# LSTM scan with a residual: the scaled output gate of both groups made by GpSimd in place of VectorE

### What is the reference?

```python
def _L0_cond_ref(x, h0, Wx, Wh, b):
    xW = jnp.einsum('ntd,dg->ntg', x, Wx) + b
    def step(carry, xw_t):
        prev_h, prev_c = carry
        a = xw_t + prev_h @ Wh
        i = jax.nn.sigmoid(a[:, :Hdim])
        f = jax.nn.sigmoid(a[:, Hdim:2 * Hdim])
        o = jax.nn.sigmoid(a[:, 2 * Hdim:3 * Hdim])
        g = jnp.tanh(a[:, 3 * Hdim:])
        next_c = f * prev_c + i * g
        next_h = o * jnp.tanh(next_c)
        return ((next_h, next_c), next_h)
    c0 = jnp.zeros_like(h0)
    _, hs = jax.lax.scan(step, (h0, c0), jnp.swapaxes(xW, 0, 1))
    return jnp.swapaxes(hs, 0, 1)
x = x + _L0_cond_ref(x, cond_1024, L0_cond_Wx, L0_cond_Wh, L0_cond_b)
# x (16, 512, 512), cond_1024 (16, 512), Wx and Wh (512, 2048), b (2048,), all float32
```

### Which lines change?

The output gate of both groups moves from VectorE's program to GpSimd's, with the same operands and the same semaphores. GpSimd waits for ScalarE's tanh of the output gate (`o_ready`) and, when the scale changes with a chunk of 16 steps, for the new scale. In VectorE's order nothing else takes the two places; the operations behind them move up.

```diff
@@ in GpSimd's program @@
                 pool.wait_ge(turned_ready, NG * t + 1)
                 pool.tensor_tensor(o_preact[0][:], turned[0][:, 6:8, 0, :], turned[0][:, 6:8, 1, :], ALU.add)\
                     .then_inc(o_preact_ready[0], 1)
+                par = t % 2
+                following = (t + 1) // CHUNK % 2
+                if t + 1 < T and (t + 1) % CHUNK == 0 or t == 0:
+                    pool.wait_ge(x_scale_ready, (t + 1) // CHUNK + 1)
+                for n in range(NG):
+                    pool.wait_ge(o_ready, NG * t + n + 1)
+                    pool.tensor_scalar(o_gate[n][:], gates[par][n][:, 4, :], 1.0, scales[following][:, 1:2], ALU.add, ALU.mult)\
+                        .then_inc(h_parts_ready[n], 1)
@@ in VectorE's program @@
-                def output_gate(n):
-                    dve.wait_ge(o_ready, nth[n])
-                    dve.tensor_scalar(o_gate[n][:], gates[par][n][:, 4, :], 1.0, scales[following][:, 1:2], ALU.add, ALU.mult)\
-                        .then_inc(h_parts_ready[n], 1)
-
@@
                 add_three(1)
                 new_cell(0)
-                output_gate(0)
                 add_last(1)
                 gate_products(1)
                 high_of_h(0)
@@
                 new_cell(1)
                 full_h(0)
-                output_gate(1)
                 low_of_h(0)
                 high_of_h(1)
                 full_h(1)
```

### What did one profiled run look like?

The page is one execution under the profiler, slowest core; times in us unless marked ns, Lnnn a source line. Parts: engine busy times, 40 slices in busy tenths (PEclk is TensorE's granted clock), DMA queues, the critical chain, the costliest instruction groups (busy, mean ns, idle before and its releaser), DMA issues.

```text
span 1870.8 us, 104928 instructions
## 1 busy us (share of the span) xinstructions
PE 1691.8 (90%) x45116; PEld 1064.5 (57%) x45116; DVE 1766.2 (94%) x9739; ACT 1084.4 (58%) x3985; POOL 168.8 (9%) x536
## 2 busy tenths in 40 slices
PE   1899999999999999999999999999999999999997
PEld 0555555555555555555555555555555555555554
DVE  8999999999999999999999999999999999999998
ACT  4555555555555555555655555555655555556554
POOL 0000000000000000000000000000000000000000
PEclk9999999999999999999999999999999999999999
DMA  5000000000000000000000000000000000000000
GB/s 208 15 26 21 21 25 21 21 21 26 21 21 26 21 21 23 24 21 21 26 20 20 26 21 21 21 26 21 21 26 21 21 23 23 21 21 26 18 12 14
DMA packets 39058, 48.96 MB, mean 26 GB/s; under 512 B 4416, under 2 KB 36160, under 8 KB 38592
## 3 DMA queue, kind: packets, MB, share of 16 engines
q1 hardware_dynamic: 37152, 37.77, 6.4%
q10 hardware_dynamic: 1440, 4.49, 0.6%
HBM read 25.46 MB, written 16.78 MB: 23 GB/s over the span
## 4 chain that ended last, share of the span: by engine, by line
DVE 76%; PE 21%; issue 2%; DMA 1%; ACTq 0%; DVEq 0%
DVE turned L500 21%; PE acc L301 12%; DVE mailbox L504 12%; DVE products L513 10%; PE acc L307 8%; DVE o_gate L518 6%; DVE h_halves L529 4%; DVE gates L523 4%; DVE h_halves L538 4%; DVE h_feat L533 3%; DVE x_halves L483 3%; DVE out_ring L565 3%; DVE o_preact L508 3%; DVE x_tops L576 2%; DMA wh<-in_wh 1%
## 5 line engine op out<-in xcount | busy, mean ns | idle before, releaser
L301 PE MATMUL acc<-wh_low,h_halves 128*32 128x256 f16 x16384 | 719.6, 274 | 134.4 <-DVE h_halves L529 132.1
L307 PE MATMUL acc<-wh_high,h_halves 128*32 128x256 f16 x16384 | 724.9, 275 | 0.2
L250 ACT ACTIVATE gates<-mailbox 128x96 f32<-128x96 f32 x1024 | 256.3, 250 | 639.6 <-DVE mailbox L504 639.6
L293 PE MATMUL x_acc<-wx_high,x_halves 128*32 128x512 f16 x8192 | 621.0, 380 | 1.1 <-ACT x_acc L224 1.1
L301 PEld LDWEIGHTS acc<-wh_low,h_halves 128*32 128x32 f16 x16384 | 389.7, 96 | 395.0 <-DVE h_halves L529 381.8
L500 DVE STREAM_TRANSPOSE turned<-acc 128x256 f32<-128x256 f32 x1024 | 458.1, 447 | 58.0 <-PE acc L307 52.1
L307 PEld LDWEIGHTS acc<-wh_high,h_halves 128*32 128x32 f16 x16384 | 343.5, 96 | 132.4 <-DVE h_halves L538 6.8
L293 PE MATMUL x_acc<-wx_low,x_halves 128*32 128x512 f16 x4096 | 399.1, 379 | 0.0
L227 ACT ACTIVATE acc<-x_acc,step_mask 128x512 f32<-128x512 f32 x512 | 328.4, 642 | 3.9 <-PE x_acc L293 3.9
L184 POOL TENSOR_TENSOR o_preact<-turned 128x32 f32<-128x32 f32 x512 | 165.6, 323 | 1696.8 <-DVE turned L500 1696.8
L504 DVE TENSOR_TENSOR mailbox<-turned 128x96 f32<-128x96 f32 x1024 | 269.9, 264 | 17.6
(11 more groups left out here) (66 smaller groups left out, 534.8 us busy)
## 6 DMA issues: line engine op xcount, KB each, us to landing
out<-out_ring SPq DMA_DIRECT2D x128, 128.0 KB, 2.1
x_ring<-in_x SPq DMA_DIRECT2D x120, 128.0 KB, 2.9
wx<-in_wx ACTq DMA_DIRECT2D x4, 512.0 KB, 8.1
wx<-in_wx SPq DMA_DIRECT2D x4, 512.0 KB, 8.1
wh<-in_wh SPq DMA_DIRECT2D x4, 512.0 KB, 16.7
wh<-in_wh ACTq DMA_DIRECT2D x4, 512.0 KB, 17.0
x_ring<-in_x SPq DMA_DIRECT2D x2, 512.0 KB, 16.5
b_rows<-in_b ACTq DMA_DIRECT2D x1, 256.0 KB, 21.2
```

Of the source, the lines that this page charges most:

```text
L250: act.activation(gates[par][n][:, 1:4, :], preact[n].rearrange("p (g c) b -> p g (c b)", c=2), ACT.Tanh, scale=rescale[chunk % 2]).then_in ...
L293: last = pe.matmul(x_acc[pair % 2][32 * j:32 * j + 32], x_halves[:, pair % (CHUNK // 2), c, half], w[:, c].rearrange("p (n q) g -> p q n g ...
L301: pe.matmul(acc[par][32 * j:32 * j + 32, n, 0:GL], h_halves[1 - par][:, c, 0:2], w_low["wh"][:, c, n * Q + j], start=False, stop=False, sk ...
L307: last = pe.matmul(acc[par][32 * j:32 * j + 32, n, 0:GL], h_halves[1 - par][:, c, 1:3], w_high["wh"][:, c, n * Q + j], start=False, stop=c ...
```

### How fast was the old version?

| | before |
|---|---|
| time, median of 3 runs | 1871.62 us (1871.56 to 1872.72) |
| the profiled execution's own time | 1872.67 us |
| its span | 1870.8 us |
| TensorE busy | 1691.8 us (90%) |
| VectorE busy | 1766.2 us (94%), 9739 instructions |
| ScalarE busy | 1084.4 us (58%) |
| GpSimd busy | 168.8 us (9%), 536 instructions |
| the output gate on VectorE (L518) | 1024 times, mean 236 ns, 241.2 us |
| the sum for the output gate on GpSimd (L184) | 512 times, mean 323 ns, 165.6 us |
| chain that ended last | VectorE 76%, TensorE 21% |

### What was predicted before the run?

A step of about 3.54 us was taken as a loop of short dependent operations; GpSimd's second gate would delay group 1's high part of h by 0.03 us, times 512, 15 us, giving 1887 us, range 1859 to 1950.

### Did it help?

The kernel needs nearly the same time, 0.39% less.

The changed kernel takes 1864.35 us (median of 6 runs, 1864.18 to 1864.43) where the kernel before took 1871.5 us on the same chip: a ratio of 0.9961 (95% interval 0.9948 to 0.9973). It is faster by 0.4%, 7.15 us or 0.014 us a step. The spans of the two profiled executions differ by more, 1870.8 against 1862.2 us or 0.017 us a step, mostly because the profiled execution before took 1872.67 us, 1.2 us above the median.

What follows compares the result with a forecast made beforehand.

Steps and rivals of the forecast that it cites:

- The first freed slot buys nothing: Ahead of group 1's products on VectorE: no gain, since they start 0.03 us behind ScalarE's three gates.
- The gain is capped near 0.02 us a step by the tanh of the cell: Group 1's high part of h, released by the cell tanh, gains at most 0.02 us a step, 10 us in all.
- The way to the other side: GpSimd's second gate takes 0.3 us or less, ready before the cell tanh; 0.02 us a step won, 1861 us.
- GpSimd's gate comes last and makes the high part 0.03 us late: Second output gate with 0.36 us operation moves group 1's high part of h 0.03 us a step later, 15 us.
- The tanh of the output gate starts about 0.04 us earlier: Second output gate's tanh on ScalarE ends about 0.04 us before 902.09, because the last sum moves into the freed slot.
- the path that was in doubt: Second output gate's way through GpSimd to VectorE's high part: gate plus wake at 902.51 to 902.55, called a tie.
- The first output gate has over 0.3 us to spare: The first group's gate, made on GpSimd, is ready over 0.3 us before it is needed.
- Each 0.1 us that GpSimd is longer costs 51 us: Each 0.1 us added to GpSimd's operation adds 51 us to the kernel's time.

### Why the forecast of a slower kernel was wrong

The forecast was 1887 us, slower by 15 us; the kernel took 1864.35 us, faster by 7.

**The main cause of the outcome.** With the second group's output gate out of VectorE's order, the low part of h behind it starts 0.028 us earlier and the high part of group 1 0.018 us earlier in each step, and TensorE takes each part as it arrives. The gain is so small for two reasons. The low part can't start before VectorE's own full value of h is done (it now starts 0.035 us behind it), and the gate's place had filled most of that wait. And the high part then starts 0.033 us behind the end of ScalarE's tanh of the cell, which releases it; VectorE's order alone would have let it start an estimated 0.01 us earlier (it comes 0.134 us behind the low part's start now, 0.125 us before). The result is 0.014 us a step by the times, 7 us of 1871.5. GpSimd's longer operation costs nothing, since its gate is there 0.07 us before the cell's tanh ends.

With only the second group's gate on GpSimd the kernel took 1866.17 us, 0.9964 of the time before; with both gates 0.9961 and 0.9963; with only the first group's 1872.74 us, 0.9999. With the same GpSimd work but h made without waiting for it the ratio was 0.9955, the same within the intervals.

**"The first freed slot buys nothing": right.** Group 1's products wait for ScalarE's three gates, which end 0.03 us before the products start in both kernels. VectorE now idles 53.6 us in all in front of that operation, where it had 0.0 us.

**"The gain is capped near 0.02 us a step by the tanh of the cell": right.** The high part came 0.018 us earlier. It starts 0.050 us behind that tanh's end before and 0.033 us behind it after; with GpSimd's gate not waited for it is 0.033 us too. The way to the other side that the forecast named, the gate there before the cell's tanh and 1861 us, is what happened; it had a chance of only 0.28.

**"GpSimd's gate comes last and makes the high part 0.03 us late": wrong, and this was the step that failed.** The forecast summed 0.08 us of start, 0.36 us of operation and 0.06 us to wake VectorE, 0.50 us from the end of the output gate's tanh to the high part. In the changed kernel GpSimd's gate starts 0.10 us behind that tanh's end and its row is 0.31 us, so it is done after 0.41 us. How fast it wakes VectorE shows where the gate truly comes last: in the kernel that makes it twice, VectorE started 0.03 us behind GpSimd's end. That makes 0.44 us; with only the second gate moved it is 0.39 + 0.03 = 0.42 us. So the way was oversized by 0.06 to 0.08 us: the start was near enough, the operation too long by 0.05 us, and the wake by 0.03 us. No row stood behind those 0.06 us for the wake, and ScalarE's gates released VectorE after 0.03 us in the trace before.

**"The tanh of the output gate starts about 0.04 us earlier": right in kind, too small.** It starts 0.12 us behind the tanh of the first cell where it started 0.19 us behind it (901.67 and 901.86 before, 897.66 and 897.78 after), 0.07 us earlier, and the forecast's sum had counted only half of its 0.04 us. The last sum of group 1, moved into the freed first slot, is ready for it. So that slot isn't worthless to the path that was in doubt: it makes slack, though no time. The forecast let the gate release the high part 0.05 us after the cell's tanh could. Each of the two corrections, the shorter way or the earlier tanh, takes off 0.05 to 0.06 us and alone makes a tie; together they make the 0.07 us of slack. That is what the kernel with only the second gate moved shows: without the earlier tanh its gate ends 0.01 us before the cell's tanh.

**"The first output gate has over 0.3 us to spare": nearly.** It ends 0.28 us before its high part starts, and 0.03 us of that is the wake.

**"Each 0.1 us that GpSimd is longer costs 51 us": right once the slack is used up.** When the gate was made twice and so came 0.27 us later, the first 0.07 us were free and the rest cost 0.193 us a step: 1964.64 us. Four times the columns, 0.08 us more, cost only about 3 us. The forecast had put the kernel on the wrong side of this kink, 0.05 us behind it where it lay 0.07 us before it.

**The column count hardly matters.** With 96 more columns GpSimd's operation ended 0.08 us later, 0.08 us / 96 = 0.8 ns each. The Trainium skill, GPSIMD Engine Reference, section "Elementwise — side-by-side cycle accounting", gives 1.03 cycles an element for bodies of at most two operations, an estimated 0.08 us for 96 at the 1.2 GHz it uses there; the trace agrees.

### What carries over to other kernels?

When two producers release one operation and the forecast hangs on which comes last, the answer is a kink: flat on one side, full cost times the step count on the other. Sum the doubtful way from its releaser's end to the consumer's start and give it bounds; if the margin is smaller than the spread of those bounds, the likeliest outcome is no more than the sign of a difference of estimates. Moving work off a busy engine gains only the distance to the next releaser, and that can be the engine's own earlier result: here an operation of 0.24 us left VectorE twice a step and 0.014 us a step was won.

### What did the runs show of the hardware?

- GpSimd's fixed share dominates: 128x32 took 0.31 us and 128x128 0.39 us in the same place. But the same 128x32 operation has rows of 0.29 to 0.39 us. In the changed kernel, a row of 0.39 us and one of 0.32 us of the first group's gate end equally far behind their tanh: started at 896.95 and 900.47, the tanhs were followed by gates of 897.34 + 0.32 and 900.79 + 0.39, both 0.71 us later. So the end of a GpSimd row was the thing to read. Start and duration moved against each other here, but not everywhere: with only the second gate moved, a start later by 0.07 us at the same 0.29 us moved the end by 0.07 us. The first group's gate ends 0.49 us behind its tanh's end and the second group's 0.41 us; why is open.
- Two GpSimd operations in a row without a wait started 0.30 us apart (900.18 and 900.48), about the duration of one, while VectorE's high part and full value of group 1 start 0.11 us apart with durations of 0.18 to 0.19 us (902.54 and 902.65 in the kernel before).
- VectorE's low part of h, which reads two SBUF tiles, took 0.22 us in the kernel that makes the gate twice, where GpSimd's operation ran beside it nearly from its start (900.47 and 900.48), and 0.19 us in the changed kernel. The Trainium skill, SBUF — State Buffer, section "Who interferes with whom", says that a VectorE instruction with two SBUF inputs contends with a GpSimd instruction that reads SBUF; the same page's section "SBUF: two separate sides" says that of such a pair the one that starts first has the shared ports for its whole instruction and the other is fully blocked. The trace shows 0.03 us more and not one waiting for the other's end: both rows ran side by side, and GpSimd's still ended in 0.30 us.
